# Gates of layers 1 and 2 from the tangent of half their argument, and a plan with other durations

**Trace summary.** One profiled execution on the slowest core, in us unless ns is written; L12 is line 12 of the kernel. 1 busy time (PEld: TensorE's weight loads), 2 busy tenths in 40 slices (PEclk: granted clock), 3 DMA queues, 4 the chain that ended last, 5 costly groups with the idle time before them and its releaser, 6 DMA issues.

```text
span 1723.1 us, 18805 instructions
## 1 busy us (share of the span) xinstructions
PE 1318.3 (77%) x5858; PEld 657.6 (38%) x5858; DVE 1119.6 (65%) x2929; ACT 811.3 (47%) x2052; POOL 694.6 (40%) x705
## 2 busy tenths in 40 slices
PE   5789886746779686557577668577879978887998
PEld 3245443333344343222334433433534534533444
DVE  6542317569996957996999897986642543426365
ACT  2345442746748676447567558548235320210010
POOL 2000000478888888748858788874000000000000
PEclk8699898967899687678878789889989989997999
DMA  6000000455555557636636665653000121021000
GB/s 232 6 1 1 10 7 1 104 145 158 160 165 160 176 163 212 169 98 180 177 109 212 177 183 174 184 163 94 7 16 1 69 49 32 1 50 35 9 13 25
DMA packets 59380, 169.07 MB, mean 98 GB/s; under 512 B 15632, under 2 KB 20304, under 8 KB 58640
## 3 DMA queue, kind: packets, MB, share of 16 engines
q0 software_dynamic: 40960, 134.25, 27.9%
q1 hardware_dynamic: 18320, 33.61, 6.2%
HBM read 163.00 MB, written 4.82 MB: 97 GB/s over the span
## 4 chain that ended last, share of the span: by engine, by line
PE 39%; DVE 26%; ACT 12%; issue 9%; POOL 7%; DMA 4%; SPq 1%; another core or an unknown queue 1%; DVEq 0%; ACTq 0%; POOLq 0%
POOL bufR L1826 6%; PE psum L1159 5%; PE psum L1025 4%; ACT bufR L1184 3%; DVE bufB L1516 3%; DVE bufR L1389 3%; PE psum L1037 3%; ACT bufR L1256 3%; PE psum L1103 2%; PE psum L829 2%; PE psum L1082 2%; DVE x_sb L1407 2%; PE psum L960 2%; DVE bufR L1583 2%; PE psum L952 2%
## 5 line engine op out<-in xcount | busy, mean ns | idle before, releaser
L1826 POOL DMA_INDIRECT bufR<-in_table,rowid x512 | 557.3, 1089 | 238.9 <-issue 125.1
L1184 ACT ACTIVATE bufR<-bufR 128x256 f32<-128x256 f32 x512 | 205.7, 405 | 88.8 <-DVE bufR L1389 70.2
L1389 DVE TENSOR_TENSOR bufR<-bufR 128x1024 f32<-128x1024 f32 x128 | 159.9, 1252 | 46.1 <-DMA bufR<-in_table,rowid 45.5
L829 PE MATMUL psum<-bufB 32*128 32x308 f32 x768 | 102.1, 610 | 98.2 <-DVE bufB L1516 79.8
L1025 PE MATMUL psum<-xtf,wf 128*128 128x512 f32 x320 | 151.9, 619 | 22.2 <-DVE x_sb L1452 10.9
L1516 DVE TENSOR_REDUCE bufB<-psum 128x8 f32<-128x1232 f32 x96 | 138.0, 1437 | 38.8 <-PE psum L829 38.3
L1853 POOL TENSOR_TENSOR x_sb<-x_sb,wattn 128x256 f32<-128x256 f32 x16 | 11.0, 726 | 306.5 <-DMA wattn<-in_attn 181.8
L1452 DVE TENSOR_TENSOR x_sb<-x_sb,psum 128x256 f32<-128x256 f32 x128 | 50.6, 417 | 112.3 <-PE psum L960 64.6
L1846 POOL TENSOR_TENSOR x_sb<-x_sb,wattn 128x256 f32<-128x256 f32 x32 | 24.9, 810 | 234.4 <-DMA wattn<-in_attn 175.0
L1786 DVE SCALAR_TENSOR_TENSOR x_sb<-psum,bufR,x_sb 128x256 f32<-128x256 f32 x128 | 61.9, 484 | 74.6 <-PE psum L1159 67.8
L1193 ACT ACTIVATE bufR<-bufR,ew 128x256 f32<-128x256 f32 x128 | 63.9, 505 | 97.5 <-DVE ew L1397 88.3
(11 more groups left out here) (236 smaller groups left out, 2568.1 us busy)
## 6 DMA issues: line engine op xcount, KB each, us to landing
bufR<-in_table,rowid POOLq DMA_INDIRECT x512
wf<-in_ffn SPq DMA_DIRECT2D x2, 2304.0 KB, 18.7
bufR<-in_ffn SPq DMA_DIRECT2D x1, 2696.5 KB, 16.9
wattn<-in_attn SPq DMA_DIRECT2D x4, 641.0 KB
wf<-in_rope SPq DMA_DIRECT2D x4, 512.0 KB
bufB<-in_ffn SPq DMA_DIRECT2D x1, 2048.0 KB, 8.4
scr_corr<-bufR SPq DMA_DIRECT2D x16, 128.0 KB, 2.4
bufR<-scr_corr SPq DMA_DIRECT2D x4, 512.0 KB
```

The costliest lines, as they stand in the source:

```text
L829: ins = mm(psum[:, z, 0:PAR * S], q[r, g, i * P:(i + 1) * P], keysm[r, g, b, :, 0:S], start=True, stop=True)
L1184: own.mark(act(row, row, ACT.Identity, accum_out=dots[:, g % 4, j:j + 1]))
L1389: tt(rows, rows, cast(xg[c % 2][:, i, :].unsqueeze(1), [P, GRP, D]), ALU.mult).then_inc(f1_mu, 1)
L1826: eng.indirect_dma_start(ring[:, s * GRP + j, :], None, io["table"], bass.IndirectOffsetOnAxis(ap=rowid[c % 2][:, at + j:at + j + 1], axis ...
```

**Timings so far.**

| | before |
|---|---|
| median of 3 runs | 1735.88 us |
| the profiled execution | 1725.06 us, span 1723.1 us |
| TensorE matmuls busy | 1318.3 us (77%) |
| VectorE busy | 1119.6 us (65%) |
| ScalarE busy | 811.3 us (47%) |
| GpSimd busy | 694.6 us (40%) |

**Reference program.**

```python
# layer 1: h is 2 x 1024 tokens, inter = 512
dots = jnp.einsum('td,thkd->thk', x, down_embed[indices])       # rows gathered by index
w = silu(dots) * softmax(scores)                                # times the gathered up_embed rows
dense = (silu(x @ w_gate.T) * (x @ w_up.T)) @ w_down.T
# layer 2: 8 experts of 128 hidden features, a shared one of 256
g = jnp.einsum('th,eih->tei', x, w_gate)
u = jnp.einsum('th,eih->tei', x, w_up)
hmid = jax.nn.silu(g) * u
y = jnp.einsum('tei,ehi->teh', hmid, w_down)
out = jnp.einsum('te,teh->th', combine, y) + shared(x)
```

**Modification.** ScalarE computes the hyperbolic tangent of half the gate's argument (`ACT.Tanh` with a scale of 0.5) where it computed Silu. VectorE then has two operations where it had one: (tanh + 1) times bank 6, and half of that times bank 7. The second waits for the first through VectorE's own semaphore (`own.link`). That is 16 blocks in layer 1 and 40 in layer 2. In the plan's table four ScalarE durations change: scores 2.4 to 2.25, the gates 1.45 to 0.65 and 1.1 to 0.65, the gathered dot products with their sums (`th`) 2.05 to 2.75; on VectorE the gates go from 0.69 to 1.4.

```diff
--- before.py
+++ after.py
@@ -76,10 +76,10 @@
     PE=dict(kv=3.9, X=1.45, Q=4.1, p1=1.0, mt=0.7, s=1.6, r=1.5, w=2.4, t=0.5, o=0.75, y=1.1, h0=2.0, y0=3.7, q1=4.6, sm1=1.25,
             gu1=4.9, y1=2.1, lg2=2.6, gu2=3.95, y2=2.4, K3=3.9, V3=6.4, q3=3.7, co=8.8, tp=3.0, o3=9.5, y3=2.0, lg3=2.2, gt3=0.6,
             be3=1.9, u3=1.9),
-    ACT=dict(kv=0.9, N2=1.2, N4=2.05, X=1.1, Q=1.35, mt=0.6, s=2.4, r=1.4, w=0.6, o=0.6, h0=1.2, q1=1.15, gu1=1.45, 
-             th=2.05, sc=0.5, lg2=1.4, gu2=1.1, K3=1.3, V3=1.2, q3=1.55, co=1.0, tp=0.5, o3=1.1, lg3=0.6, gt3=0.6),
-    DVE=dict(kv=3.1, N1=2.05, N3=0.97, p1=1.45, t=0.64, y=0.43, h0=0.7, y0=0.43, sm1=3.9, gu1=0.69, mu=1.25,
-             ew=0.41, ad=1.6, ga=0.42, Q=5.6, lg2=5.0, gu2=0.69, y2=1.5, ks3=2.95, vs3=2.9, tp=3.8, y3=0.85, l3=1.0, lg3=6.5,
+    ACT=dict(kv=0.9, N2=1.2, N4=2.05, X=1.1, Q=1.35, mt=0.6, s=2.25, r=1.4, w=0.6, o=0.6, h0=1.2, q1=1.15, gu1=0.65, 
+             th=2.75, sc=0.5, lg2=1.4, gu2=0.65, K3=1.3, V3=1.2, q3=1.55, co=1.0, tp=0.5, o3=1.1, lg3=0.6, gt3=0.6),
+    DVE=dict(kv=3.1, N1=2.05, N3=0.97, p1=1.45, t=0.64, y=0.43, h0=0.7, y0=0.43, sm1=3.9, gu1=1.4, mu=1.25,
+             ew=0.41, ad=1.6, ga=0.42, Q=5.6, lg2=5.0, gu2=1.4, y2=1.5, ks3=2.95, vs3=2.9, tp=3.8, y3=0.85, l3=1.0, lg3=6.5,
              be3=1.9, u3=0.98),
     POOL=dict(bo=3.2, gf=5.1, ad=0.8, bo3=5.6))
 SIGNAL, LAND, BIAS_LATER = 0.22, 4.0, 10.0
@@ -1296,7 +1296,7 @@
 
             def gate1(c, m):
                 eng.wait_ge(f1_g, 4 * c + m + 1)
-                act(sg1, bank(6), ACT.Silu).then_inc(f1_sg, 1)
+                act(sg1, bank(6), ACT.Tanh, scale=0.5).then_inc(f1_sg, 1)
 
             def top1(c):
                 eng.wait_ge(f1_sc, c + 1)
@@ -1308,7 +1308,7 @@
 
             def gate2_up2(c, m):
                 eng.wait_ge(f2_g, M2 * c + GUS.index(m) + 1)
-                act(sg2, bank(6), ACT.Silu).then_inc(f2_sg, 1)
+                act(sg2, bank(6), ACT.Tanh, scale=0.5).then_inc(f2_sg, 1)
 
             def keys3():
                 ring_left(eng)
@@ -1585,7 +1585,8 @@
 
             def gate1(c, m):
                 eng.wait_ge(f1_sg, 4 * c + m + 1)
-                tt(hm1[:, m, :], sg1, bank(7), ALU.mult).then_inc(f1_hm, 1)
+                own.link(stt(sg1, sg1, 1.0, bank(6), ALU.add, ALU.mult))
+                stt(hm1[:, m, :], sg1, 0.5, bank(7), ALU.mult, ALU.mult).then_inc(f1_hm, 1)
 
             def top1(c):
                 eng.wait_ge(f1_tk, 4 * c + 4)
@@ -1661,7 +1662,8 @@
                 eng.wait_ge(f2_sg, M2 * c + q + 1)
                 if c == LAST and q >= 7:
                     eng.wait_ge(f2_y, 9 * c + max(q - 8, 0) + 1)
-                tt(hm2[:, q % 7, :], sg2, bank(7), ALU.mult).then_inc(f2_hm, 1)
+                own.link(stt(sg2, sg2, 1.0, bank(6), ALU.add, ALU.mult))
+                stt(hm2[:, q % 7, :], sg2, 0.5, bank(7), ALU.mult, ALU.mult).then_inc(f2_hm, 1)
 
             def out2(c, e):
                 r = OUTS.index(e)
```

**Predicted.** No single engine was taken to bound the kernel; VectorE is fullest in the gathers, TensorE leads behind them. VectorE +22 us, table loads -30 us and plan 0 sum to -8 us: 1727 us, range 1695 to 1758.

**Outcome.** Slower: a run takes 0.67% more time than it did.

The kernel after takes 1746.45 us in the median of 34 runs, the one before 1736.08 us in 34 runs of the same job. The ratio is 1.0067, with a 95% interval of 1.0049 to 1.0085: slower by 0.67%, which is 11.6 us (the two medians are 10.4 us apart). The profiled execution of the kernel after spans 1730.8 us against 1723.1 us before; both are shorter than their medians, and they show 7.7 us of the difference.

The account below looks back on a forecast made before the run.

Parts of the forecast that it names:

- the case of within 2%: Whole kernel: the measured time ends within 2% of the time before; chance 0.72.
- the sign: Whole kernel: the change was to make it faster, by a sum of -8 us.
- The table loads: ScalarE, around gates and score exponentials: 47 loads of 1.283 us go, 60 us, about half on a path, -30 us.
- the half: ScalarE: about half of the 60 us was on a path, since a load delays the exponential or gate behind it, -30 us.
- the reading that every such load: Gates: the Silu load before 30 of 56 blocks lies between TensorE's gate product and its next.
- The second operation: VectorE, gates: 56 added operations of 0.78 us, 44 us; about half shows in the gather stage, which has no slack, +22 us.
- The plan: Order of all engines: the new order can move either way by some 15 us; taken as 0 or a little gain.
- The reason given for a gain: Plan's durations: a little gain because the sums get the length they have.
- The rival named: VectorE's chain carries nearly all 44 us, loads removed give 20 us: 1760 us; slower by over 2% had chance 0.11.

**Why the prediction was wrong.**

The forecast was 1727 us against 1735.88 us, 0.5% faster. Measured were 1746.45 us against 1736.08 us, 0.67% slower. The time is within the range of 1695 to 1758 us and the case of within 2% came, but the sign was wrong.

**The main cause.** The second VectorE operation of each gate costs more than the table loads give back. With the order of every engine held, the second operation costs 13.8 us with the tangent (1720.75 to 1734.57 us) and 19.4 us with Silu (1727.04 to 1746.46 us); the removal of 49 table loads is worth 6.3 us with one operation and 11.9 us with two. Together the new gates are slower by 0.37% (0.11 to 0.64%), 6.4 us (the medians are 7.5 us apart). The new order of the plan is a second cause: alone, with Silu and one multiply, it made the kernel 0.66% slower (0.44 to 0.88%). How the 0.67% divides between the two is not shown, since the gates alone leave 0.30% for the plan, and the plan alone leaves almost nothing for the gates.

**The table loads: the step that failed.** It said that about 47 loads of 1.283 us, 60 us of ScalarE, would go, and that half of that, 30 us, lay on the path, since a load delays the exponential or the gate behind it. The count and the size held: 49 loads, 62.3 us of busy time. The Trainium skill, "ScalarE: Activation LUTs", section "Table sets: the hidden batching unit", lists the tangent in the same set as the exponential and so no load between the two; this case's trace agrees, with 14 and 16 loads at the gates before and none and one after. What failed is the half: the kernel gained 6.3 us with one VectorE operation and 11.9 us with two, 2.5 to 5 times less than 30. Had 30 us come back, the new gates would have come out faster at either measured cost of the second operation.

Two things took the gain. At the gates, 14 of the 30 loads were free: they ended before their operand was there, as the one that began at 1122.31 us, ran for 1.28 us and was followed by 3.00 us of waiting. That also corrects the reading that every such load lies between TensorE's gate product and its next. Of the 28 loads before exponentials only one was followed by a wait; the others did delay the activation behind them. For these the forecast was right as far as the next activation, and wrong about the end of the kernel. The chain of work that ended last held 30.7 us of the loads at the gates and exponentials, close to the 30 us of the forecast. With the tangent and a single multiply it held 3.3 us, yet the span fell by 3.5 us alone: GpSimd's share of the chain rose from 7% to 18%, as other paths ended nearly as late. ScalarE was busy for 62.3 us less and idle for 58.8 us more, 18.9 us of it before the scaling of the gathered rows, 13.1 us before layer 2's gates, 11.8 us before the dot products, 8.7 us before layer 1's gates and 6.2 us before the exponentials. That ScalarE had room was to be read before: it was busy for 811.3 of 1723.1 us.

**The second operation: too dear in the forecast, and only in part where it was placed.** It said 56 operations of about 0.78 us, 44 us, of which 22 us show, because VectorE has no slack where the gathers run. They take 0.68 to 0.69 us each, 38.6 us, and 13.8 to 19.4 us show. VectorE is the fullest engine of that stage (713.9 of 858 us before). But with the tangent only 3.3 of 12.7 us were lost up to the last gather, and 9.6 us between it and the last attention matmul, where VectorE is about half busy; with Silu it was 14.8 us and then 7.9 us. So a full VectorE is not needed for the cost. In the code the gate's PSUM banks are not given back, and the next product that reads the gate does not start, until the second operation is done. TensorE's waits for the last VectorE operation of a gate, over both layers and both products, come to 27.9 us with the tangent and one operation and to 49.9 us with two (28.7 + 7.7 + 9.8 + 3.7).

**The plan: taken as zero or a little gain.** Alone it cost 11.4 us, by a ratio of 0.66%. Within the change it shows with less, 0.67% against 0.37% for the gates in the old order; those two intervals (0.49 to 0.85% and 0.11 to 0.64%) overlap. The reason given for a gain, that the sums get the length they have, was a wrong reading: a group of sums takes 1.94 us, the old plan had 2.05 and the new one has 2.75. Which durations cost the time stays open: with the tangent gates, the order from the sums' and scores' durations gave 0.79% (0.48 to 1.10%) and that from the gates' durations 0.49% (0.16 to 0.82%). The first holds the wrong length and is the slower of the two, but the intervals overlap. TensorE's granted clock was a little lower with the new plan alone, 0.853 against 0.858 in the mean of the runs, and whether that is cause or effect is not shown.

**The rival named** was that VectorE's 44 us nearly all show while the loads give 20 us, for 1760 us. Its direction was right; both sizes were too large, as the loads gave 6.3 to 11.9 us and the operations 13.8 to 19.4 us. Its 1760 us also lay outside the stated range.

**What to carry to other kernels.**

Before a table load is counted as time to be won, look at the activation behind it: if that still waits for its operand, the load was free. If it does not, ask whether another path ends nearly as late: 27.4 us of loads left the chain that ended last here, and the span fell by 3.5 us, so a share of that chain is no forecast of the gain. Work added between an engine's result and the engine that waits for it is paid there, even where the engine that does the work is half idle. A list scheduler's durations are best checked against the trace and then judged by timing the order that they give, alone: none of the three new orders timed with the new gates was faster than the old one (0.49, 0.67 and 0.79% slower than the kernel before, against 0.37%).

**What was not expected of the hardware.**

The same removal of loads is worth more when VectorE has more to do (11.9 us against 6.3 us), and the second operation costs less when the loads are gone (13.8 us against 19.4 us). Both are the same difference of 5.6 us between four medians; with intervals of about 0.3% on either side of each ratio, this is a hint and no more.

A switch of tables cost 1.283 us and nothing beside it. In the timeline of ScalarE before, the instruction before a load at 1108.94 us ends at 1108.92 us, and the tangent behind it starts at 1110.23 us, 0.01 us after its end. The Trainium skill, "ScalarE: Activation LUTs", section "What ACT_TABLE_LOAD costs", gives 1283 ns for the load, as measured here, and about 1380 ns of drain on top; no such drain shows in this trace, and the measurement decides.

A three-operand VectorE operation that reads PSUM was no slower than the two-operand one: 0.684 and 0.687 us against 0.685 us for 128x512.
